# Projecting V of a windowed attention with one matmul per 128 tokens, and placing its pieces by ten DMAs

## The chip, the cores and the metric

The kernel runs on one core of one Trainium2 chip. The metric is device time in microseconds (us) of one execution of the whole program. Three runs of the kernel before took 4420.57, 4421.65 and 4429.21 us; the median is 4421.65 us.

## The reference

Input x has shape 8 x 512 x 128 (batch, tokens, channels). Two parts follow each other.

The first part is one causal attention with 16 heads of 8 channels, then a residual and a layer norm.

The second part is a stack of 6 layers, with a residual and a layer norm at the end. One layer is:

```
x = attn_layer(shift_tokens(x)) + x      # 16 heads of 64, windows of 32 tokens
x = ffn_layer(shift_tokens(x)) + x       # layer norm, W1 (128 x 682), gelu gate, W2 (341 x 128)

attn_layer:
  q, k, v = split(x @ Wqkv)              # Wqkv is 128 x 3072
  q, k = l2norm(q)*qs, l2norm(k)*ks      # then rotary with a scale (xpos)
  for window w: keys/values = window w-1 and window w   (64 tokens)
    sim  = q_w @ keys^T * 8, masked      # a query sees itself and the 32 tokens before it
    out_w = softmax(sim) @ values        # values: 64 tokens x 64
  return out @ Wo
```

The change concerns `v`: how it is projected, and how the 64 values rows of each window come to lie where the last matmul reads them.

## The kernel before, in words

**Tiling.** Six layers times 8 batches are 48 iterations. An iteration is cut into 8 units (u = 0 to 7): 2 halves of the heads (8 heads each, hf = u // 4) times 4 blocks of 128 tokens (j = u % 4). So there are N = 384 units, n = 0 to 383. Everything is in float32; each matmul of the program appears in the trace as two MATMUL instructions.

**The pipeline.** Every engine runs a loop `step(n)`, written out in full, over the same n. In step n the engines work on unit n (projection of q, k, v; norms; rotation), on unit m = n-1 (transposes of k and q, scores, maxima), on m2 = n-2 (softmax, transposed probabilities, product with V) and on m3 = n-3 (transposed output). The feed-forward part and the output projection of the iteration before are spread over the same steps by `ff(n, spot)`; v in that code equals u for the iteration just left. Order within an engine is the order of the code, and engines meet in semaphores; there is no planner.

**TensorE in step n** (lines 1052 to 1136): q and k of unit n (L1067, two matmuls of 512 columns); transposes of the output `on` (L889 through the helper `turn`); V of unit n (L1083); ff(n, 0); transposes of k, then a wait until ScalarE has squared q and k of unit n, then transposes of q (both L889 on `qkr`); transposes of the probabilities `pr` (L889); ff(n, 1); mask (L1112) and scores (L1120); product with V (L1132); ff(n, 2). What ff holds depends on u: mostly one matmul of 512 columns at spot 0 (none at u = 5), for example L1147, L1192 (mean, u = 4) or L1140.

**V before.** Four matmuls per unit (L1083): each takes 64 tokens and the 4 heads of one parity r, and writes 64 partitions by 256 columns; `tile_position` puts them into the left or right half of the array. The result in PSUM (`VB`) is already in two partition halves, one per parity. ScalarE copies each half (L562, two copies of 64 x 512) straight into `vB`.

**The two arrays.** `vA` and `vB` are block-diagonal: a cell c holds, for 4 head pairs, 128 partitions by (2 heads x 64). Partitions 0 to 63 are 64 tokens of the even head, 64 to 127 the same tokens of the odd head; the other two quarters are zeros. `vB` has the cells whose windows start at tokens 64c, `vA` the cells that start 32 tokens earlier. So the block-diagonal product (L1132) uses vA for even windows and vB for odd ones. SyncE's queue (SP) fills `vA` out of `vB` with four DMAs per unit (L329, L330; `windows(n)`), rows of 4 KB. The product in step n+2 waits for these DMAs (L1127).

**ScalarE in step n**: exponential (L511; at u = 7 it comes later, after a gelu); copy and square of q and k (L524, L527); output copy `oT` (L534); the two copies of kT (L546), qT (L549), pT (L554); V (L562); at u = 6 two gelus (L571) follow, at u = 7 one, with table loads.

**VectorE**: sum and reciprocal of the softmax (L730, L733), sum of squares (L746), rotation (L750, L762), maxima and subtraction (L770, L774), scaled output (L782), normalised q and k (L789), and the feed-forward's elementwise work. **GpSimd (POOL)**: sine part (L394), clamp (L402), power -1/2 (L405). Before its first step GpSimd zeroes `vB`'s empty quarters and vA's first cell (L412, L414, L416).

**SP's queue** also loads the next layer's weights between the windows: W1 and W2 (L291, L293) at batch 1, u = 2, of each layer after the first, ahead of that unit's `windows`. TensorE first reads W1 in the same step, at L1180, in ff(n, 2).

Of the kernel before, what the change touches and what calls it, by code (L numbers as in the profile page):

```python
# [30 lines left out]
P = 128  # L31
# [80 lines left out]
    return [(f, v) for f, v in ((it - 2, u + UNITS), (it - 1, u)) if 0 <= f < ITERS and v < LAG]  # L112


def need(eng, sem, value):

    if isinstance(value, int) and value <= 0:
        return
    eng.wait_ge(sem, value)  # L119


def build(nc, x, wq1_d, wk1_d, wv1_d, wqkv_d, qs_d, ks_d, wo_d, lng_d, lnb_d, w1_d, b1_d, w2_d, b2_d,
          rot_d, masks_d, ident_d, parts_d, out):
    with ExitStack() as ctx:
# [31 lines left out]
        mx1 = sb("mx1", [P, NT, H1])  # L156
        p1_vwin = sb("p1_vwin", [P, 2 * GH * T])
        p1 = p1_vwin[:].rearrange("p (a r t) -> p a r t", a=2, r=GH)
        vA, vB = (x[:].rearrange("p (c r d) -> p c r d", r=2, d=D) for x in (qv1, p1_vwin))
        rl1 = sb("rl1", [P, NT * GH])  # L160
        y1 = sb("y1", [P, NT, C])
        bn = sb("bn", [P, NT, 6])
# [108 lines left out]
        def _(sp):  # L271
# [46 lines left out]
                load_x(b)  # L318
            def windows(n):
                j = n % NT  # L320
                sp.wait_ge(v_copied, 2 * n + 2)
                sp.wait_ge(v_zeroed, 3)
                need(sp, pv_done, n - 2)
                need(sp, vwin_in[n % 2], 64 * (n // 2))
                own = 2 * j * HP
                wide = HP * (2 if j < NT - 1 else 1)
                for r in range(2):
                    early, late = slice(64 * r, 64 * r + WIN), slice(64 * r + WIN, 64 * r + 2 * WIN)
                    sp.dma_start(vA[late, own:own + 2 * HP], vB[early, own:own + 2 * HP]).then_inc(vwin_in[n % 2], 16)  # L329
                    sp.dma_start(vA[early, own + HP:own + HP + wide], vB[late, own:own + wide]).then_inc(vwin_in[n % 2], 16)  # L330

            for n in range(N):
                l, b, it, u, hf, j = unit_of(n)
# [23 lines left out]
        def _(pool):  # L357
# [51 lines left out]
            make_table(0)  # L409
            pool.wait_ge(stream_in, 2 * B)  # L410
            pool.wait_ge(tab_done, 1)
            pool.memset(vB[0:64, :, 1, :], 0.0).then_inc(v_zeroed, 1)  # L412
            pool.wait_ge(v_zeroed, 1)
            pool.memset(vB[64:128, :, 0, :], 0.0).then_inc(v_zeroed, 1)  # L414
            pool.wait_ge(v_zeroed, 2)
            pool.memset(vA[:, 0:HP], 0.0).then_inc(v_zeroed, 1)  # L416
            pool.wait_ge(v_zeroed, 3)
            for n in range(N + LAG):
                step(n)
            with pool.Fori(0, B) as b:  # L420
# [5 lines left out]
        def _(act):  # L426
# [86 lines left out]
            def step(n):  # L513
                l, b, it, u, hf, j = unit_of(n)
                m, m2, m3 = n - 1, n - 2, n - 3
                late = u == 7 and n >= 2 * UNITS - 1
                if 0 <= m2 < N and not late:
                    exponential(m2)
                if n < N:

                    act.wait_ge(proj_done, n + 1)
                    need(act, sin_done, n)
                    need(act, cos_done, n)
                    nc.scalar.activation(raw.rearrange("p h d -> p (h d)"), QK.rearrange("p a n -> p (a n)"),  # L524
                                         ACT.Copy).then_inc(raw_done, 1)
                    need(act, red_done, n)
                    nc.scalar.activation(sq.rearrange("p h d -> p (h d)"), QK.rearrange("p a n -> p (a n)"),  # L527
                                         ACT.Square).then_inc(sq_done, 1)
                if 0 <= m3 < N:

                    it3, hf3, j3 = m3 // UNITS, m3 % UNITS // NT, m3 % NT
                    act.wait_ge(ot_done, m3 + 1)
                    need(act, y_half, 2 * it3 - 1 + hf3)
                    nc.scalar.activation(oT[:, hf3 * HP:(hf3 + 1) * HP, j3 * P:(j3 + 1) * P],  # L534
                                         SB_.rearrange("p (h t) -> p h t", t=P), ACT.Copy).then_inc(ot_copied, 1)
                ff(n, 0)
                if 0 <= m2 < N and late:
                    exponential(m2)
                if 0 <= m < N:

                    mj = m % NT
                    act.wait_ge(kt_done, m + 1)
                    need(act, s_done, m)
                    for r in range(2):
                        rows = slice(64 * r, 64 * r + 64)
                        nc.scalar.activation(kT[rows, :, r, PAD + mj * P:PAD + (mj + 1) * P],  # L546
                                             KB[rows, :].rearrange("p (h t) -> p h t", t=P), ACT.Copy).then_inc(kt_copied, 1)
                    act.wait_ge(qt_done, m + 1)
                    nc.scalar.activation(qT[:].rearrange("p h t -> p (h t)"), QK[:, 1, :], ACT.Copy).then_inc(qt_copied, 1)  # L549
                if 0 <= m2 < N:  # L550

                    act.wait_ge(pt_done, m2 + 1)
                    need(act, pv_done, m2)
                    nc.scalar.activation(pT[:].rearrange("p h t -> p (h t)"), QK[:, 0, :], ACT.Copy).then_inc(pt_copied, 1)  # L554
                ff(n, 1)
                if n < N:

                    act.wait_ge(v_done, n + 1)
                    need(act, pv_done, n - 3)
                    for r in range(2):  # L560
                        rows = slice(64 * r, 64 * r + 64)
                        nc.scalar.activation(vB[rows, 2 * j * HP:2 * (j + 1) * HP, r, :],  # L562
                                             VB[rows, :].rearrange("p (c d) -> p c d", d=D), ACT.Copy).then_inc(v_copied, 1)
                ff(n, 2)

            def gelu(f, c, bank):
# [320 lines left out]
        def _(pe):  # L887
# [164 lines left out]
            def step(n):  # L1052
# [23 lines left out]
                    last.then_inc(ot_done, 1)  # L1076
                if n < N:

                    need(pe, v_copied, 2 * n)
                    wv = wqkv[:, 2 * INNER + hf * 512:2 * INNER + (hf + 1) * 512].rearrange("p (h r d) -> p r h d", r=2, d=D)  # L1080
                    for c in range(2):
                        for r in range(2):
                            last = nc.tensor.matmul(VB[64 * r:64 * r + 64, c * HP * D:(c + 1) * HP * D].rearrange("p (h d) -> p h d", d=D),  # L1083
                                                    stream[:, batch(b, at + 64 * c, 64)], wv[:, r],
                                                    start=True, stop=True, tile_position=(0, 64 * r))
                    last.then_inc(v_done, 1)
                ff(n, 0)
                if 0 <= m < N:

# [34 lines left out]
                if 0 <= m2 < N:  # L1124

                    pe.wait_ge(pt_copied, m2 + 1)
                    pe.wait_ge(vwin_in[m2 % 2], 64 * (m2 // 2 + 1))  # L1127
                    need(pe, o_done, m2)
                    for h in range(HP):
                        for w in range(NW):  # L1130
                            v = vB if w % 2 else vA
                            last = nc.tensor.matmul(OB[32 * w:32 * w + 32, h * P:(h + 1) * P], pT[:, h, 32 * w:32 * w + 32],  # L1132
                                                    v[:, (2 * (m2 % NT) + w // 2) * HP + h].rearrange("p r d -> p (r d)"),
                                                    start=True, stop=True, tile_position=(0, 32 * w))
                    last.then_inc(pv_done, 1)
                ff(n, 2)
# [130 lines left out]
```

## Time and profile before

| | us |
|---|---|
| median of 3 runs | 4421.65 |
| profiled execution | 4425.4 |
| its span, first to last instruction | 4423.6 |
| TensorE matmul busy (share) | 4035.3 (91%) |
| VectorE busy | 3644.5 (82%) |
| ScalarE busy | 2961.2 (67%) |
| GpSimd busy | 2827.3 (64%) |
| DMA queue of SP, share of 16 DMA engines | 20.6% |

The profiled execution is one run, 1.8 us longer than its span. Busy means that some instruction of the engine was under way; a matmul's end is modelled. In a timeline a row gives start, duration, engine, line, what it writes and reads, and in brackets how long the engine sat idle before it and which instruction released it. PE is the matmul side of TensorE, PEld its weight loads, DVE VectorE, ACT ScalarE, POOL GpSimd, SPq the DMA issues of SP. Where several equal instructions follow each other, one row stands for them (x8), its duration from the first start to the last end.

### The profile page before, as it was taken

What the parts mean: (1) busy time and instruction counts of PE and PEld (TensorE: products, weight loads), DVE (VectorE), ACT (ScalarE), POOL (GpSimd) and SP (SyncE); (2) the same over time, 40 slices, a digit from 0 to 9 for tenths busy, and PEclk for the clock granted to TensorE, in tenths of its full rate; (3) what the DMA queues carried; (4) which work ended last, traced back from release to release, by engine and by line L of the source; (5) the groups of instructions that cost most, each with busy time, mean ns of one, the idle gap of its engine ahead of it and who ended that gap; (6) DMA issues with size and microseconds to landing.
All of it is one profiled execution on the core that took longest, in us unless ns stands there. A gap on an engine that the chain in (4) does not pass through costs nothing.

```text
span 4423.6 us, 108244 instructions
## 1 busy us (share of the span) xinstructions
PE 4035.3 (91%) x41611; PEld 2422.6 (55%) x41611; DVE 3644.5 (82%) x4816; ACT 2961.2 (67%) x4794; POOL 2827.3 (64%) x1239
## 2 busy tenths in 40 slices
PE   7888779999999999999999999999999999999995
PEld 3444445555555555555555555555555555555553
DVE  5565668888888888888888888888888888888885
ACT  4445456776767677777777767777676777767773
POOL 1000067777777777777777777777777777777772
PEclk9899989999999999999999999999999999999997
DMA  2000012222222222222222222222222222222221
GB/s 60 3 5 5 0 37 53 54 50 52 68 60 52 53 53 50 70 59 52 50 52 61 63 56 55 50 50 67 62 52 51 54 50 69 58 54 50 50 55 33
DMA packets 107722, 218.74 MB, mean 49 GB/s; under 512 B 34550, under 2 KB 51572, under 8 KB 107252
## 3 DMA queue, kind: packets, MB, share of 16 engines
q1 hardware_dynamic: 107252, 212.27, 20.6%
q8 instruction: 319, 5.23, 0.5%
q14 instruction: 151, 1.24, 0.1%
HBM read 21.33 MB, written 2.10 MB: 5 GB/s over the span
## 4 chain that ended last, share of the span: by engine, by line
issue 54%; POOL 44%; PE 1%; ACT 1%; DVE 0%; POOLq 0%; DVEq 0%; ACTq 0%
POOL heads_qk L394 19%; POOL rn L405 13%; POOL cl L402 10%; POOL frs L387 1%; PE banks L1067 0%; POOLq L119 0%; PE banks L1120 0%; ACT heads_qk L527 0%; PE banks L1132 0%; ACT kT L546 0%; POOL tab L378 0%; DVE heads_qk L750 0%; DVE heads_qk L762 0%; ACT qT L549 0%; PE banks L1192 0%
## 5 line engine op out<-in xcount | busy, mean ns | idle before, releaser
L394 POOL TENSOR_TENSOR heads_qk<-heads_qk,tab 128x1024 f32<-128x1024 f32 x384 | 916.1, 2386 | 801.6 <-ACT heads_qk L524 800.8
L405 POOL TENSOR_TENSOR rn<-cl,neghalf 128x16 f32<-128x16 f32 x384 | 1362.1, 3547 | 32.0
L1067 PE MATMUL banks<-wqkv,stream 128*128 128x512 f32 x1536 | 739.3, 604 | 1.6 <-ACT stream L465 1.3
L524 ACT ACTIVATE heads_qk<-banks 128x1024 f32<-128x1024 f32 x384 | 393.1, 1024 | 404.9 <-PE banks L1067 402.9
L746 DVE TENSOR_REDUCE ss<-heads_qk 128x16 f32<-128x1024 f32 x384 | 464.2, 1209 | 236.4 <-ACT heads_qk L527 234.0
L546 ACT ACTIVATE kT<-banks 64x512 f32<-64x512 f32 x768 | 454.5, 592 | 213.1 <-PE banks L889 203.8
L789 DVE TENSOR_TENSOR qkr<-heads_qk,rn 128x1024 f32<-128x1024 f32 x384 | 481.6, 1254 | 109.8 <-POOL rn L405 109.8
L511 ACT ACTIVATE pr<-sm 128x512 f32<-128x512 f32 x384 | 242.0, 630 | 445.5 <-DVE sm L774 445.0
L750 DVE TENSOR_TENSOR heads_qk<-heads_qk,tab 128x1024 f32<-128x1024 f32 x384 | 534.8, 1393 | 0.0
L1120 PE MATMUL banks<-kT,qT 128*32 128x128 f32 x12288 | 415.9, 275 | 112.2 <-ACT qT L549 93.8
L1120 PEld LDWEIGHTS banks<-kT,qT 128*32 128x32 f32 x12288 | 323.9, 109 | 339.9 <-ACT kT L546 339.9
L402 POOL TENSOR_SCALAR cl<-ss 128x16 f32<-128x16 f32 x384 | 463.5, 1207 | 33.5 <-DVE ss L746 33.4
L889 PEld LDWEIGHTS banks<-ident,qkr 128*128 128x128 f32 x3072 | 354.5, 141 | 226.4 <-issue 205.6
L762 DVE TENSOR_TENSOR heads_qk<-heads_qk 128x1024 f32<-128x1024 f32 x384 | 468.8, 1221 | 8.6 <-issue 0.2
L562 ACT ACTIVATE p_vwin<-banks 64x512 f32<-64x512 f32 x768 | 452.0, 589 | 9.3
L1067 PEld LDWEIGHTS banks<-wqkv,stream 128*128 128x128 f32 x1536 | 280.8, 191 | 319.7 <-issue 318.0
L889 PE MATMUL banks<-ident,qkr 128*128 128x128 f32 x3072 | 411.7, 275 | 17.7 <-DVE qkr L789 13.2
L1147 PE MATMUL banks<-oT,wo 128*128 128x512 f32 x768 | 421.0, 631 | 1.1 <-DVE fh L798 1.1
L1083 PE MATMUL banks<-wqkv,stream 128*64 128x256 f32 x3072 | 417.1, 392 | 0.0
L1132 PE MATMUL banks<-qv,pT 128*32 128x128 f32 x6144 | 413.8, 273 | 0.0
L1132 PE MATMUL banks<-p_vwin,pT 128*32 128x128 f32 x6144 | 403.3, 273 | 0.0
L480 ACT ACTIVATE p_vwin<-banks 128x256 f32<-128x256 f32 (+3 forms) x512 | 199.7, 439 | 288.7 <-PE banks L959 286.2
(135 smaller groups left out, 7244.9 us busy)
## 6 DMA issues: line engine op xcount, KB each, us to landing
qv<-p_vwin SPq DMA_DIRECT2D x1344, 128.0 KB, 2.4
qv<-p_vwin SPq DMA_DIRECT2D x192, 64.0 KB, 2.0
wqkv<-in_L_ffn_Wqkv_dram SPq DMA_DIRECT2D x12, 768.0 KB, 5.1
wo<-in_L_ffn_Wo_dram SPq DMA_DIRECT2D x6, 512.0 KB, 4.0
xin<-in_L_attn_x_dram SPq DMA_DIRECT2D x8, 256.0 KB, 2.8
w<-in_L_ffn_W_dram SPq DMA_DIRECT2D x6, 341.0 KB, 3.4
out_dram<-y SPq DMA_DIRECT2D x4, 256.0 KB, 2.3
out_dram<-xin SPq DMA_DIRECT2D x4, 256.0 KB, 2.3
```

Source lines behind the costliest of these rows:

```text
L394: pool.tensor_tensor(qs_.rearrange("p (a h) d -> p a h d", a=2), raw.rearrange("p (a h) d -> p a h d", a=2), tab[:, l % 2, 2 * j + 1, :].r ...
L402: pool.tensor_scalar(cl[:], ss[:], 1e-24, None, ALU.max).then_inc(clamp_done, 1)
L405: pool.tensor_tensor(rn[:], cl[:], neghalf[:], ALU.pow).then_inc(rn_done, 1)
L546: nc.scalar.activation(kT[rows, :, r, PAD + mj * P:PAD + (mj + 1) * P], KB[rows, :].rearrange("p (h t) -> p h t", t=P), ACT.Copy).then_inc ...
L746: nc.vector.tensor_reduce(ss[:], sq, AX.X, ALU.add).then_inc(red_done, 1)
L750: nc.vector.tensor_tensor(qc.rearrange("p (a h) d -> p a h d", a=2), raw.rearrange("p (a h) d -> p a h d", a=2), tab[:, l % 2, 2 * j, :].r ...
L762: nc.vector.tensor_tensor(qc.rearrange("p h (t f) -> p h t f", t=2), qc.rearrange("p h (t f) -> p h t f", t=2), qs_.rearrange("p h (t f) - ...
L789: nc.vector.tensor_tensor(qkr[:], qc, rn[:].unsqueeze(2).broadcast_to([P, 2 * HH, D]), ALU.mult).then_inc(norm_done, 1)
L889: return nc.tensor.transpose(dst, src, ident[:])
L1067: last = nc.tensor.matmul(QK[:, i, :], stream[:, batch(b, at, P)], wqkv[:, i * INNER + hf * 512:i * INNER + hf * 512 + 512], start=True, s ...
L1120: last = nc.tensor.matmul(SB_[32 * w:32 * w + 32, h * P:(h + 1) * P].rearrange("p (r k) -> p r k", r=2), qT[:, h, 32 * w:32 * w + 32], kT[ ...
L1132: last = nc.tensor.matmul(OB[32 * w:32 * w + 32, h * P:(h + 1) * P], pT[:, h, 32 * w:32 * w + 32], v[:, (2 * (m2 % NT) + w // 2) * HP + h] ...
```

## The change

V is projected by one matmul per unit: 128 tokens by 512 columns, on the full array. `VB` then has tokens on its partitions and (parity r, head pair, d) in its columns. ScalarE copies it with one copy of 128 x 512 into a new ring of three buffers `vn`. From `vn`, SP places the pieces of both `vA` and `vB` with ten DMAs per unit (eight where j = 3), 32 or 64 rows of 1 KB each. The layout of a cell changes from (head pair, r, d) to (r, head pair, d), so the product reads its 128 columns as two runs of 64 that lie 1 KB apart. GpSimd zeroes five parts instead of three. The semaphore counts follow.

```diff
+def landed(n):
+    return sum(16 * (8 if k % NT == NT - 1 else 10) for k in range(n, -1, -2))
...
-        vA, vB = (x[:].rearrange("p (c r d) -> p c r d", r=2, d=D) for x in (qv1, p1_vwin))
+        vA, vB = (x[:].rearrange("p (c r h d) -> p c r h d", r=2, h=HP, d=D) for x in (qv1, p1_vwin))
+        vn = sb("vn", [P, 3, 2, HP, D])
...
             def windows(n):
                 j = n % NT
-                sp.wait_ge(v_copied, 2 * n + 2)
-                sp.wait_ge(v_zeroed, 3)
+                sp.wait_ge(v_copied, n + 1)
+                sp.wait_ge(v_zeroed, 5)
                 need(sp, pv_done, n - 2)
-                need(sp, vwin_in[n % 2], 64 * (n // 2))
-                own = 2 * j * HP
-                wide = HP * (2 if j < NT - 1 else 1)
+                need(sp, vwin_in[n % 2], landed(n - 2))
+                done = vwin_in[n % 2]
                 for r in range(2):
-                    early, late = slice(64 * r, 64 * r + WIN), slice(64 * r + WIN, 64 * r + 2 * WIN)
-                    sp.dma_start(vA[late, own:own + 2 * HP], vB[early, own:own + 2 * HP]).then_inc(vwin_in[n % 2], 16)
-                    sp.dma_start(vA[early, own + HP:own + HP + wide], vB[late, own:own + wide]).then_inc(vwin_in[n % 2], 16)
+                    rows, early, late = (slice(64 * r + i, 64 * r + k) for i, k in ((0, 2 * WIN), (0, WIN), (WIN, 2 * WIN)))
+                    sp.dma_start(vA[late, 2 * j, r], vn[0:WIN, n % 3, r]).then_inc(done, 16)
+                    sp.dma_start(vA[rows, 2 * j + 1, r], vn[WIN:3 * WIN, n % 3, r]).then_inc(done, 16)
+                    if j < NT - 1:
+                        sp.dma_start(vA[early, 2 * j + 2, r], vn[3 * WIN:P, n % 3, r]).then_inc(done, 16)
+                    sp.dma_start(vB[rows, 2 * j, r], vn[0:2 * WIN, n % 3, r]).then_inc(done, 16)
+                    sp.dma_start(vB[rows, 2 * j + 1, r], vn[2 * WIN:P, n % 3, r]).then_inc(done, 16)
...
-            pool.memset(vB[0:64, :, 1, :], 0.0).then_inc(v_zeroed, 1)
-            pool.wait_ge(v_zeroed, 1)
-            pool.memset(vB[64:128, :, 0, :], 0.0).then_inc(v_zeroed, 1)
-            pool.wait_ge(v_zeroed, 2)
-            pool.memset(vA[:, 0:HP], 0.0).then_inc(v_zeroed, 1)
-            pool.wait_ge(v_zeroed, 3)
+            for k, part in enumerate((vB[0:64, :, 1], vB[64:128, :, 0], vA[0:64, :, 1], vA[64:128, :, 0], vA[:, 0])):
+                need(pool, v_zeroed, k)
+                pool.memset(part, 0.0).then_inc(v_zeroed, 1)
+            pool.wait_ge(v_zeroed, 5)
...
                     act.wait_ge(v_done, n + 1)
-                    need(act, pv_done, n - 3)
-                    for r in range(2):
-                        rows = slice(64 * r, 64 * r + 64)
-                        nc.scalar.activation(vB[rows, 2 * j * HP:2 * (j + 1) * HP, r, :],
-                                             VB[rows, :].rearrange("p (c d) -> p c d", d=D), ACT.Copy).then_inc(v_copied, 1)
+                    need(act, pv_done, n - 2)
+                    nc.scalar.activation(vn[:, n % 3].rearrange("p r h d -> p (r h d)"), VB, ACT.Copy).then_inc(v_copied, 1)
...
-                    need(pe, v_copied, 2 * n)
+                    need(pe, v_copied, n)
                     wv = wqkv[:, 2 * INNER + hf * 512:2 * INNER + (hf + 1) * 512].rearrange("p (h r d) -> p r h d", r=2, d=D)
-                    for c in range(2):
-                        for r in range(2):
-                            last = nc.tensor.matmul(VB[64 * r:64 * r + 64, c * HP * D:(c + 1) * HP * D].rearrange("p (h d) -> p h d", d=D),
-                                                    stream[:, batch(b, at + 64 * c, 64)], wv[:, r],
-                                                    start=True, stop=True, tile_position=(0, 64 * r))
-                    last.then_inc(v_done, 1)
+                    nc.tensor.matmul(VB.rearrange("p (r h d) -> p r h d", r=2, d=D), stream[:, batch(b, at, P)], wv,
+                                     start=True, stop=True).then_inc(v_done, 1)
...
-                    pe.wait_ge(vwin_in[m2 % 2], 64 * (m2 // 2 + 1))
+                    pe.wait_ge(vwin_in[m2 % 2], landed(m2))
...
-                            last = nc.tensor.matmul(OB[32 * w:32 * w + 32, h * P:(h + 1) * P], pT[:, h, 32 * w:32 * w + 32],
-                                                    v[:, (2 * (m2 % NT) + w // 2) * HP + h].rearrange("p r d -> p (r d)"),
+                            last = nc.tensor.matmul(OB[32 * w:32 * w + 32, h * P:(h + 1) * P].rearrange("p (r d) -> p r d", r=2), pT[:, h, 32 * w:32 * w + 32],
+                                                    v[:, 2 * (m2 % NT) + w // 2, :, h],
                                                     start=True, stop=True, tile_position=(0, 32 * w))
```

## Rows read from the trace of the kernel before

**Rows 1.** The page, part 1: busy time, share and instructions of each engine.

```profile
PE 4035.3 (91%) x41611; PEld 2422.6 (55%) x41611; DVE 3644.5 (82%) x4816; ACT 2961.2 (67%) x4794; POOL 2827.3 (64%) x1239
```

**Rows 2.** Windows: length, busy PE, PEld, DVE, ACT, POOL; clock, DMA share, GB/s.

```profile
1000.00:3900.00 2900.00, 2742.48 (x29290) 1684.07 (x29289) 2519.23 (x3091) 2069.19 (x3182) 2146.91 (x929) 1.00 0.24 56
```

**Rows 3.** Waits in 1000 to 3900 us: waiter and releaser, total, times, longest.

```profile
PEld banks L1120 <- ACT kT L546: 259.4, 296, 1.3
...
ACT kT L546 <- PE banks L889: 153.3, 222, 1.4
```

**Rows 4.** Timeline of a unit with u = 2, TensorE and ScalarE.

```profile
2009.76 0.60 PE L889 MATMUL banks<-ident,on 128*128 128x128 f32 x4
...
2010.29 1.08 PE L1083 MATMUL banks<-wqkv,stream 128*64 128x256 f32 x8
...
2011.30 1.13 PE L1147 MATMUL banks<-oT,wo 128*128 128x512 f32 x2
...
2012.27 1.04 PE L889 MATMUL banks<-ident,qkr 128*128 128x128 f32 x8
...
2012.90 1.21 ACT L546 ACTIVATE kT<-banks 64x512 f32<-64x512 f32 x2 [0.52 <-PE banks L889]
...
2013.14 0.60 PE L889 MATMUL banks<-ident,pr 128*128 128x128 f32 x4
...
2013.58 1.02 PE L1147 MATMUL banks<-oT,wo 128*128 128x512 f32 x2
...
2014.14 0.60 ACT L549 ACTIVATE qT<-banks 128x512 f32<-128x512 f32 x1
2014.44 0.38 PE L1112 MATMUL banks<-maskb,identb 128*128 128x512 bf16 x1
...
2014.88 0.32 PE L1120 MATMUL banks<-kT,qT 128*32 128x128 f32 x4
```

**Rows 5.** Timeline, u = 4, around the mean's matmul.

```profile
2028.27 1.22 DVE L789 TENSOR_TENSOR qkr<-heads_qk,rn 128x1024 f32<-128x1024 f32 x1 [0.56 <-POOL rn L405]
...
2030.12 0.70 DVE L816 TENSOR_TENSOR stream<-banks,stream 64x512 f32<-64x512 f32 x1
...
2030.87 0.30 PEld L1192 LDWEIGHTS banks<-stream,mean_w 128*128 128x128 f32 x2 [0.59 <-DVE stream L816]
```

**Rows 6.** Timeline, u = 5, the squares and the transposes that wait for them.

```profile
2040.16 1.02 ACT L527 ACTIVATE heads_qk<-banks 128x1024 f32<-128x1024 f32 x1
...
2040.59 1.37 PE L889 MATMUL banks<-ident,qkr 128*128 128x128 f32 x8
```

**Rows 7.** Timeline, u = 7, the late exponential.

```profile
2060.28 1.28 ACT L511 ACT_TABLE_LOAD   x1
...
2062.25 0.44 PE L889 MATMUL banks<-ident,pr 128*128 128x128 f32 x2 [1.84 <-ACT pr L511]
```

**Rows 8.** The page, part 5: ScalarE's copies of V.

```profile
L562 ACT ACTIVATE p_vwin<-banks 64x512 f32<-64x512 f32 x768 | 452.0, 589 | 9.3
```

**Rows 9.** The page, part 6: DMA issues, KB each, us to landing.

```profile
qv<-p_vwin SPq DMA_DIRECT2D x1344, 128.0 KB, 2.4
...
w<-in_L_ffn_W_dram SPq DMA_DIRECT2D x6, 341.0 KB, 3.4
```

**Rows 10.** Timeline: two issues of one unit on SP.

```profile
2017.52 0.59 SPq L329 DMA_DIRECT2D qv<-p_vwin  x1
...
2018.15 0.59 SPq L330 DMA_DIRECT2D qv<-p_vwin  x1
```

**Rows 11.** Timeline: W1 of layer 1, issue and first use.

```profile
1304.02 0.58 SPq L291 DMA_DIRECT2D w<-in_L_ffn_W_dram  x1
...
1310.24 1.27 PEld L1180 LDWEIGHTS banks<-lnb,w 128*128 128x128 f32 x12 [0.20 <-issue]
```

**Rows 12.** Timeline: GpSimd at the start of the second part.

```profile
585.29 1.80 POOL L414 MEMSET p_vwin<- 64x2048 f32 x1
...
588.46 2.35 POOL L394 TENSOR_TENSOR heads_qk<-heads_qk,tab 128x1024 f32<-128x1024 f32 x1 [0.79 <-POOL qv L416]
```

## The prediction

> **What bounds the kernel now.** I read the page's busy shares first: TensorE 91%, VectorE 82%, the rest well below [rows 1]. The share is an average over both parts of the program, so next come the windows: in 1000 to 3900 us, inside the layers, TensorE is busy 2742 of 2900 us (95%), VectorE 2519 (87%), at a clock of 1.00, the upper level of 2.4 GHz [rows 2]. These 2900 us hold 296 units, 9.80 us each. TensorE is the bound, but 95% is not 100%, and VectorE is near. So the waits decide which part of a saving on TensorE reaches the end. Two matter. The scores (L1120) wait in every one of the 296 units for ScalarE's kT and qT [rows 3]: in rows 4, qT ends at 14.14 + 0.60 = 14.74 and the scores start at 14.88. And ScalarE's kT waits for TensorE's transposes in 222 of 296 units, 0.69 us on average (6 of the 8 values of u) [rows 3]. There ScalarE's chain is itself started by TensorE, and what TensorE saves ahead of the transposes moves the scores by as much. In the others it does not. So I went through one iteration in the timeline, unit by unit, looking for what each wait hangs on.
>
> **TensorE's saving per unit.** Start to start in rows 4, with the array whole (L889, L1147) or in halves (L1083):
> - transposes of `on` until V: 10.29 - 9.76 = 0.53. The same four instructions ahead of a full-array matmul (pr to L1147): 13.58 - 13.14 = 0.44.
> - V: 11.30 - 10.29 = 1.01. A full-array matmul of 512 columns that follows full-array work: 14.44 - 13.58 = 0.86.
> - the matmul behind V: 12.27 - 11.30 = 0.97, against the same 0.86.
>
> The changed V is such a full-array matmul, so the saving is 0.09 + 0.15 + 0.11 = 0.35 us per unit. Bounds: if V alone counts and it costs the 0.97 of a matmul behind a change of tile shape, 0.04; at most 0.35, as 0.86 is the least row of this size. I take 0.35, because the neighbours of the new V are full-array instructions exactly like those of the L1147 with 0.86. Its right operand is read in runs of 64, as L1083 read it too.
>
> **What of it arrives.** One iteration has 8 units, and there are 48.
> - u = 0, 1, 2: V lies ahead of the k transposes, which kT awaits. ScalarE was idle 0.52 before kT in rows 4; with the transposes 0.35 earlier, kT starts 0.35 earlier, with 0.17 left. All of it arrives: 3 x 0.35 = 1.05.
> - u = 3 and 4: at u = 4 the mean (L1192) waits for L816, which stands behind L789, which waits for GpSimd's power [rows 5]. That chain begins with the projection at u = 3, ahead of both V matmuls. L1192 starts at 30.87, L816 ends at 30.82. TensorE only waits longer here; V of u = 3 and of u = 4 buy nothing, except the 0.1 behind the mean's matmul. 0.1.
> - u = 5: no matmul stands between V and the transposes, and the q transposes wait for the squares: the square ends at 40.16 + 1.02 = 41.18, and the eight instructions take 1.37 instead of 1.04 [rows 6, 4]. The squares hang on the projection, and ScalarE works without a gap from them to kT. 0.
> - u = 6: a gap before kT as at u = 2. 0.35. The gain has to pass ScalarE's two gelus ahead of u = 7's raw copy; they are dense with V's copy, and this is the one place where the shorter copy is needed. Two copies of 589 ns become one; a copy of 128 x 512 takes 0.60 [rows 8, 4]. So 0.58 comes free, more than 0.35. Elsewhere that 0.58 lands in front of a wait and gives nothing.
> - u = 7: TensorE waits 1.84 for the exponential [rows 7], whose ScalarE chain runs from the projection over copy, square, oT, gelu and a 1.28 us table load. V is inside the wait. 0.
>
> Sum per iteration 1.05 + 0.1 + 0.35 = 1.50; times 48 = 72 us gained.
>
> **The DMAs.** Ten issues instead of four. Two issues stand 0.63 us apart [rows 10], so SP issues for 6.3 us in a unit of 9.80. The bytes are the same, 512 KB per unit (4 x 128 before; 2 x (32+64+32+64+64) KB now), in rows of 1 KB instead of 4. The last lands about 0.5 + 9 x 0.63 + 2.4 = 8.6 us after the copy [rows 9, 10]; the product that reads it comes two units later, 2 x 9.80 less about 1 us for what lies between, some 18 us after the copy. Hidden by 9 us; the wait on TensorE never bites. What is behind it on SP: the next windows, with 3.5 us to spare, and the weight loads. The trace has no 1 KB rows between two SBUF places; below, the change costs nothing; above, see the rival.
>
> The Trainium skill (DMA: Bandwidth & Descriptors, section Bandwidth) speaks against this edit: it calls transfers under 64 KB dominated by descriptors and wants them batched to 1 MiB. Four of the ten move 32 KB, six 64 KB. By that rule each piece would still cost its fixed part. Here issues 0.63 us apart land after 2.4 us, so fixed parts overlap; the sum is not changed by the rule, only the rival below.
>
> **W1.** In five layers SP loads W1 right behind `windows` of u = 1. It is issued at 1304.02, lands 3.4 later at 1307.4, and TensorE reads it at 1310.24: 2.8 us of slack [rows 11, 9]. Now six more issues stand before it (6 x 0.63 = 3.8), while the copy of V ends 0.6 sooner and TensorE arrives 0.35 sooner. 3.8 - 0.6 + 0.35 - 2.8 = 0.7 late; between 0 and 3 (the load sharing the queue with the pieces). I take 0.4 x 5 = 2 us.
>
> **The zeros.** Two more memsets of 64 x 2048, 1.80 each, stand before GpSimd's first sine. That sine waited until 588.46, 0.79 behind the last memset, for ScalarE's copy [rows 12], so 3.6 - 0.7 = 2.9, and the first norms hang on it: 3 us, once.
>
> **ScalarE's and TensorE's new waits** (`pv_done` n-2; `v_copied` n) ask for things a step old and cost nothing; behind ScalarE's would stand the gelus.
>
> **The sum.** -72 + 2 + 3 = -67 against the profiled execution of 4425.4: 4358. That execution was 3.75 above the median of the runs, so against the median 4421.65 - 67 = 4355.
>
> **Rivals.**
> 1. All of TensorE's saving arrives: 384 x 0.35 = 134, 4421.65 - 134 + 5 = 4293. For it: TensorE is 95% busy. Against: the waits of rows 5, 6 and 7 hang on chains that start before V.
> 2. Nothing arrives: VectorE, 87% busy and in fixed order, is dense from u = 4 to u = 6, and GpSimd's chain feeds it; saved time comes back as a wait of the `on` transposes or of the scores. 4421.65 + 5 = 4427. For it: the row of L789 waiting for GpSimd [rows 5]. Against: no such wait stands before the scores in u = 0 to 2.
> 3. SP becomes the bound (the slower side). It decides from an issue pitch of 9.80 / 10 = 0.98 us. If pieces of 1 KB rows doubled the pitch to 1.26, a unit would take 12.6: (12.6 - 9.8) x 384 = 1075 more, about 5500. For it: ten issues in a row are not in the trace. Against: the pitch was 0.63 whatever came before it, and the W1 load of 341 KB issues in 0.58 [rows 11].
> 4. The product reads its 128 columns as two runs 1 KB apart. If that slowed it by 0.2 us a unit, 384 x 0.2 = 77 eat the gain. Against: the scores already read kT as two runs of 64.
>
> **Chances.** The forecast 60%; rival 1, 11%; rival 2, 17%, of which 10 within 0.2%, 4 just faster and 3 just slower; rivals 3 and 4 and worse W1 waits 12%, of which 2 end still a little faster and 10 slower. A measurement of this kernel tells 0.2% (9 us) from nothing. Faster 0.77, same 0.10, slower 0.13. The range is 4298 to 4420: from nearly all of the saving to almost none. The likeliest case alone has 4325 to 4385.
>
> **What would show it.** V as two instructions of 128 x 512, about 0.86 start to start; `on` to V 0.44; the matmul behind it 0.86. Iterations of 8 x 9.80 = 78.4 us shrink by 1.5, mostly in u = 0, 1, 2 and 6. The wait of L1192 grows by about 0.6, that of L889 on `pr` by 0.35. SP shows ten issues 0.63 apart, the last landing 9 us ahead of its product. L1180 waits under 1 us in five layers. I am wrong if the scores stop following qT by 0.14, if TensorE waits for the landings, or if V costs 0.97 or more.

## The result and the profile after

The changed kernel takes 4398.22 us (median of 5 runs, 4392.98 to 4403.34), against 4421.65 us for the kernel before in the same comparison. The ratio is 0.9941, 95% interval 0.9927 to 0.9955: 0.6% faster. Forecast were 4355 us, 67 us less; 23 came. The granted clock, averaged over a whole run, was 0.973 to 0.976 in these five runs; in the runs of the kernel before beside later experiments it was 0.982 to 0.987.

The page of the changed kernel (span; busy time; the clock in 40 slices; the costliest V group; the DMAs of V):

```profile
span 4401.5 us, 105367 instructions
...
PE 3960.1 (90%) x39307; PEld 2385.4 (54%) x39307; DVE 3645.0 (83%) x4816; ACT 2739.8 (62%) x4410; POOL 2834.1 (64%) x1241
...
PEclk9998989999999999999999999999999999999997
...
L1085 PE MATMUL banks<-wqkv,stream 128*128 128x512 f32 x768 | 394.0, 595 | 0.0
...
p_vwin<-vn SPq DMA_DIRECT2D x1536, 64.0 KB, 2.1
qv<-vn SPq DMA_DIRECT2D x768, 64.0 KB, 2.1
qv<-vn SPq DMA_DIRECT2D x1344, 32.0 KB, 1.9
```

TensorE has 75 us less matmul time than in [rows 1], but the span is only 22 us shorter. The DMAs land in 1.9 to 2.1 us. The window that answers to [rows 2] (columns as there):

```profile
1000.00:3900.00 2900.00, 2700.39 (x27711) 1665.14 (x27710) 2539.76 (x3117) 1911.26 (x2906) 2166.00 (x937) 0.99 0.23 58
```

TensorE is busy 42 us less in it, and the clock is 0.99, not 1.00. That 0.01 is where I had not looked.

First the part that went as forecast. TensorE's timeline at u = 2, the same stretch as [rows 4] (line numbers have moved: L893 are the transposes, L1085 is V, L1071 the q and k projection):

```profile
2091.58 0.60 PE L893 MATMUL banks<-ident,on 128*128 128x128 f32 x4
2092.02 1.02 PE L1085 MATMUL banks<-wqkv,stream 128*128 128x512 f32 x2
2092.88 1.02 PE L1147 MATMUL banks<-oT,wo 128*128 128x512 f32 x2
2093.74 1.04 PE L893 MATMUL banks<-ident,qkr 128*128 128x128 f32 x8
```

(A float32 matmul shows as two instructions here; a transpose, and the bf16 mask L1112, as one.) Start to start: 0.44, 0.86, 0.86; before 0.53, 1.01, 0.97. So 0.35 us per unit are gone from TensorE, term by term.

What a unit takes from one copy of q and k on ScalarE (L524 before, L531 after) to the next, by u, medians over the iterations from the third on, worked out from the starts of those instructions:

| step from u to u+1 | 0 | 1 | 2 | 3 | 4 | 5 | 6 | 7 | sum |
|---|---|---|---|---|---|---|---|---|---|
| before | 9.68 | 9.68 | 9.68 | 9.68 | 9.92 | 9.04 | 8.83 | 11.72 | 78.23 |
| after, clock up | 9.33 | 9.33 | 9.33 | 9.33 | 10.27 | 9.04 | 8.51 | 11.55 | 76.69 |
| after, 24 iterations of 46 | | | | | | | | 13.0 | |

An iteration with the clock up is 1.54 us shorter; 1.50 was forecast. But at u = 7 the step takes 11.5 to 11.6 us in 22 iterations and 13.0 in 24, with nothing between. Before, all took 11.7. This is one of the 24, TensorE's and ScalarE's rows, and below it the windows over it:

```profile
2053.74 1.28 ACT L518 ACT_TABLE_LOAD   x1
2055.04 0.63 ACT L518 ACTIVATE pr<-sm 128x512 f32<-128x512 f32 x1
...
2055.72 1.00 PE L893 MATMUL banks<-ident,pr 128*128 128x128 f32 x4 [1.99 <-ACT pr L518]
2056.52 1.92 PE L1144 MATMUL banks<-fxn,w 128*128 128x512 f32 x2
...
2058.22 0.63 PE L1112 MATMUL banks<-maskb,identb 128*128 128x512 bf16 x1
...
2058.79 1.31 PE L1120 MATMUL banks<-kT,qT 128*32 128x128 f32 x32
```

```profile
2052.00:2054.00 2.00, 1.73 (x10) 0.94 (x8) 1.36 (x3) 1.98 (x4) 2.00 (x1) 1.00 0.33 82
2054.00:2056.00 2.00, 0.28 (x2) 0.28 (x3) 1.68 (x2) 1.99 (x3) 1.92 (x3) 0.97 0.34 82
2056.00:2058.00 2.00, 2.00 (x6) 1.01 (x5) 1.69 (x3) 1.95 (x5) 2.00 (x1) 0.50 0.00 0
2058.00:2060.00 2.00, 2.00 (x38) 1.18 (x40) 0.75 (x1) 0.37 (x1) 0.50 (x1) 0.67 0.06 16
2060.00:2062.00 2.00, 2.00 (x39) 1.32 (x32) 1.79 (x3) 0.38 (x1) 0.00 (x0) 1.00 0.40 98
```

TensorE stands for 1.99 us waiting for the exponential, as in [rows 7]; then the granted clock is 0.50 of full speed, the lower level of 1.2 GHz, for some 3 us. L1144 takes 1.92 us there. Four iterations on, at the same place, the clock stays up and the two instructions of L1144 take the usual 1.02:

```profile
2368.99 1.02 PE L1144 MATMUL banks<-fxn,w 128*128 128x512 f32 x2
2369.86 0.38 PE L1112 MATMUL banks<-maskb,identb 128*128 128x512 bf16 x1
```

The 24 falls cost 35 us over the fastest such step: half of the gain.

### The profile page after: what moved, and what is told of

Same layout as the page of the kernel before. It is cut to its first block, busy times and chain, and to the rows that moved or that the text cites. A ratio compares the mean times of both kernels' runs of the same rounds, so it can differ in the third digit from the quotient of the medians.

```text
span 4401.5 us, 105367 instructions
## 1 busy us (share of the span) xinstructions
PE 3960.1 (90%) x39307; PEld 2385.4 (54%) x39307; DVE 3645.0 (83%) x4816; ACT 2739.8 (62%) x4410; POOL 2834.1 (64%) x1241
## 2 busy tenths in 40 slices
DMA packets 282822, 224.97 MB, mean 51 GB/s; under 512 B 68343, under 2 KB 275829, under 8 KB 282357
## 3 DMA queue, kind: packets, MB, share of 16 engines
q1 hardware_dynamic: 282356, 218.70, 19.6%
## 4 chain that ended last, share of the span: by engine, by line
issue 54%; POOL 44%; PE 1%; ACT 1%; DVE 0%; POOLq 0%; DVEq 0%; ACTq 0%
POOL heads_qk L403 19%; POOL rn L414 13%; POOL cl L411 10%; POOL frs L396 1%; PE banks L1071 0%; POOLq L124 0%; PE banks L1120 0%; ACT heads_qk L534 0%; PE banks L1132 0%; ACT kT L553 0%; DVE heads_qk L754 0%; POOL tab L387 0%; DVE heads_qk L766 0%; ACT qT L556 0%; PE banks L1192 0%
## 5 line engine op out<-in xcount | busy, mean ns | idle before, releaser
L1071 PE MATMUL banks<-wqkv,stream 128*128 128x512 f32 x1536 | 739.9, 604 | 1.8 <-ACT stream L472 1.3
L531 ACT ACTIVATE heads_qk<-banks 128x1024 f32<-128x1024 f32 x384 | 392.9, 1023 | 400.6 <-PE banks L1071 395.9
L793 DVE TENSOR_TENSOR qkr<-heads_qk,rn 128x1024 f32<-128x1024 f32 x384 | 481.9, 1255 | 142.4 <-POOL rn L414 140.6
L1120 PE MATMUL banks<-kT,qT 128*32 128x128 f32 x12288 | 431.8, 282 | 110.7 <-ACT qT L556 93.9
L1120 PEld LDWEIGHTS banks<-kT,qT 128*32 128x32 f32 x12288 | 334.5, 112 | 352.5 <-ACT kT L553 326.8
L893 PEld LDWEIGHTS banks<-ident,qkr 128*128 128x128 f32 x3072 | 358.3, 141 | 256.7 <-issue 214.4
L1071 PEld LDWEIGHTS banks<-wqkv,stream 128*128 128x128 f32 x1536 | 280.7, 190 | 320.7 <-issue 319.0
L893 PE MATMUL banks<-ident,qkr 128*128 128x128 f32 x3072 | 409.0, 274 | 38.7 <-DVE qkr L793 19.4
L1147 PE MATMUL banks<-oT,wo 128*128 128x512 f32 x768 | 406.9, 612 | 2.5 <-DVE fh L802 2.5
L1085 PE MATMUL banks<-wqkv,stream 128*128 128x512 f32 x768 | 394.0, 595 | 0.0
L534 ACT ACTIVATE heads_qk<-banks 128x1024 f32<-128x1024 f32 x384 | 391.1, 1019 | 0.0
```

The source lines that it names most:

```text
L793: nc.vector.tensor_tensor(qkr[:], qc, rn[:].unsqueeze(2).broadcast_to([P, 2 * HH, D]), ALU.mult).then_inc(norm_done, 1)
L893: return nc.tensor.transpose(dst, src, ident[:])
L1071: last = nc.tensor.matmul(QK[:, i, :], stream[:, batch(b, at, P)], wqkv[:, i * INNER + hf * 512:i * INNER + hf * 512 + 512], start=True, s ...
L1120: last = nc.tensor.matmul(SB_[32 * w:32 * w + 32, h * P:(h + 1) * P].rearrange("p (r k) -> p r k", r=2), qT[:, h, 32 * w:32 * w + 32], kT[ ...
```

## Experiments

Each is told against the kernel before as timed beside it. Falls are counted at u = 7 (46 steps, from the second iteration on) in the profiled execution: the step is over 0.4 us longer than the kernel's own shortest, and the trace shows the granted clock at 0.50 in it.

Five of the 46 steps are unlike the others. In them GpSimd also computes the next layer's table (`tab`), and VectorE's product `qkr` takes 3.4 us beside it instead of 1.2; in the changed kernel TensorE waits 1.4 us for `qkr` there and only 0.35 for `pr`. 41 alike steps remain.

**The doubled matmul: filling the wait.** In the changed kernel, ahead of the transposes of `pr`:

```diff
+                if u == 7 and n >= 2 * UNITS - 1:
+                    pe.wait_ge(gelu_done, (it - 1) * NF + 2)
+                    nc.tensor.matmul(F1, w1[:, 0:P], fxn[:], start=True, stop=True)
                 if 0 <= m2 < N:
                     pe.wait_ge(exp_done, m2 + 1)
```

> The changed kernel, in which the up-projection matmul L1144 of u = 7 is also done once more, ahead of the transposes of the probabilities, into the same bank, where TensorE otherwise waits 2 us for the exponential; the second time overwrites it. Theory A (clock): in the changed kernel that wait has grown from 1.84 to 1.99 us of idle time, and behind it the granted clock falls to 0.5 in 24 of 47 iterations, which makes the step from u = 7 to u = 0 13.0 us instead of 11.6 (34 us in all). With 0.86 us of work in the wait the clock stays; all 47 steps take 11.5 to 11.6; time 4398 - 34 = 4364, clock back to about 0.984. Theory B: the clock falls for another reason (less TensorE work on the whole, or the ten DMAs), and falls as often as before: 4398, half the steps at 13.0.

Measured: 4362.90 us beside 4427.13, ratio 0.9867 (0.9848 to 0.9886). No fall in 46; the steps take 11.55 to 11.56 us, and 11.7 in the five with the table. TensorE's timeline at u = 7, the extra matmul second:

```profile
1418.17 1.04 PE L893 MATMUL banks<-ident,qkr 128*128 128x128 f32 x8
1419.04 1.02 PE L1102 MATMUL banks<-fxn,w 128*128 128x512 f32 x2
1421.19 0.66 PE L893 MATMUL banks<-ident,pr 128*128 128x128 f32 x4 [1.13 <-ACT pr L518]
1421.69 1.02 PE L1147 MATMUL banks<-fxn,w 128*128 128x512 f32 x2
```

A wait of 1.13 us is left behind it, and L1147, the matmul that took 1.92 us above, takes 1.02. Work whose result is thrown away makes the kernel some 35 us faster. That the low clock took half of the saving is shown.

**The same matmul moved, not doubled.**

```diff
+                late = u == 7 and n >= 2 * UNITS - 1
+                if late:
+                    ff(n, 1)
                 if 0 <= m2 < N:
                     ...
-                ff(n, 1)
+                if not late:
+                    ff(n, 1)
```

> The changed kernel with that matmul moved rather than doubled: at u = 7 ff(n, 1) stands ahead of the transposes of the probabilities. Theory A: as in e1_twice, 4364, since the scores behind still wait for qT (ScalarE), 1.95 us after the exponential, so that the moved 0.86 us itself buys nothing. Theory B: 4398 or, if the moved 0.86 us counted by itself, 4398 - 47 x 0.5 = 4375 with half of the steps still 1.4 us longer than the others.

Measured: 4386.85 beside 4427.13, ratio 0.9909 (0.9890 to 0.9928); 13 falls. Neither theory: fewer falls, not none. (Three more stretches of low clock lie at u = 2, see "W1 first".) TensorE's wait for `pr` is cut, but the 0.86 us of work that left the place behind it opens the wait for qT there. Waits in 1000 to 3900 us of this kernel:

```profile
PE banks L1124 <- ACT qT L556: 103.4, 113, 0.9
...
PE banks L893 <- ACT pr L518: 37.4, 33, 1.1
```

The changed kernel has 68.8 us in 75 and 67.1 in 37 in these two groups. The idle time is divided, not removed.

**The move in the kernel before.** The same diff on the kernel before.

> The kernel before with the same move. Theory A: the clock never fell there at u = 7, and the scores hang on qT, so nothing changes: 4421 within 5 us. Theory B (the move itself shortens the step): 10 to 40 us faster.

Measured: 4433.41 beside 4427.13, ratio 1.0012 (1.0002 to 1.0022): the move buys nothing, and brings 3 falls where there were none.

**A longer wait in the kernel before.** One ScalarE copy more ahead of the late exponential:

```diff
+        spare = sb("spare", [P, 2 * P])
...
                 if 0 <= m2 < N and late:
+                    nc.scalar.activation(spare[:], masks[:, 4 * WIN:4 * WIN + 2 * P], ACT.Copy)
                     exponential(m2)
```

> The kernel before, with a ScalarE copy of 128 x 256 into a spare tile ahead of the late exponential, which lengthens TensorE's wait at u = 7 by about 0.27 us (V, the arrays and the DMAs as before). Theory A (the length of that wait decides): the step grows from 11.72 to 12.0 everywhere, 13 us in all, and in some or all of the 46 iterations the clock falls behind it for another 1.4 us: 4421 + 13 + (33 to 66) = 4467 to 4500, the clock under 0.98. Theory B (the clock falls because of less TensorE work or of the DMAs): no fall; 4421 + 13 = 4434.

Measured: 4447.48 beside 4427.13, ratio 1.0053 (1.0036 to 1.0070). Steps of 12.01, 4 falls. This is 20 us below theory A's range, and 4 falls look few for a wait of 2.13 us, longer than the changed kernel's 1.99; "What sorts the steps" below has the reason. So I asked for more of it, with two copies of 128 x 512 into tiles that are free there:

```diff
                 if 0 <= m2 < N and late:
+                    for to in (fdg[:].rearrange("p t c -> p (t c)"), fsq[:]):
+                        nc.scalar.activation(to, rot[:, 0:4, :].rearrange("p a d -> p (a d)"), ACT.Copy)
                     exponential(m2)
```

> The kernel before with two ScalarE copies of 128 x 512 ahead of the late exponential, into tiles that nobody reads between; the wait at u = 7 grows by some 1.0 us, where e5_before_longer's 0.29 gave a step of 12.01 and few falls. If the length of the wait works on the clock by itself: steps of 12.7 without a fall, and more falls than with e5_before_longer (about 3 in 46), 10 to all of 46 at 14.1; time 4421 + 46 + (14 to 66). If it does not (the falls of the changed kernel come from its having less matmul work elsewhere): few or none, 4421 + 46 = 4467.

Measured: 4507.32 beside 4425.10, ratio 1.0190 (1.0175 to 1.0206). 21 falls, to 14.1 and 14.2 from 12.75. V, the arrays and the DMAs are those of before here: a longer wait alone brings the falls. The weight load's wait for `pr`, this kernel's (36 times), against 72.9 us in 37 before:

```profile
PEld banks L891 <- ACT pr L511: 107.7, 36, 3.1
```

**V in halves.** The changed kernel with TensorE's part taken back:

```diff
-                    nc.tensor.matmul(VB.rearrange("p (r h d) -> p r h d", r=2, d=D), stream[:, batch(b, at, P)], wv,
-                                     start=True, stop=True).then_inc(v_done, 1)
+                    for r in range(2):
+                        for c in range(2):
+                            last = nc.tensor.matmul(VB[64 * c:64 * c + 64, r * HP * D:(r + 1) * HP * D].rearrange("p (h d) -> p h d", d=D),
+                                                    stream[:, batch(b, at + 64 * c, 64)], wv[:, r],
+                                                    start=True, stop=True, tile_position=(0, 64 * c))
+                    last.then_inc(v_done, 1)
```

> The changed kernel with V projected by four matmuls of 64 tokens x 256 columns in the two halves of the array, as before, into the same layout; the single copy, the ring and the ten DMAs stay. It takes away TensorE's 0.35 us per unit alone. If that is the whole gain, and TensorE's wait at u = 7 is short again: the steps return to 9.68, 9.92, 9.04, 8.83, 11.7 us with the clock up, and the rest of the change shows its own price: 4422 + 3 (zeros) + 5 (W1) = 4430. If the single copy or the DMAs helped by themselves: below 4420. If the DMAs cost more than W1's wait: above 4436.

Measured: 4425.43 beside 4420.71, ratio 1.0009 (1.0000 to 1.0019). All steps are back at 9.68, 9.92, 9.04, 8.83 and 11.72, and no fall is left at u = 7 (one stretch of low clock lies at u = 2, behind the wait for W1). This settles three things: the whole gain is TensorE's; the single copy, the ring, the ten DMAs, W1 and the zeros together cost 0 to 8 us; and the ten DMAs do not bring the clock down at u = 7.

**A matmul in the wait at u = 4.** The changed kernel, with work in a wait elsewhere:

```diff
+                        nc.tensor.matmul(F1, ident[:], rot[:, 0:4, :].rearrange("p a d -> p (a d)"), start=True, stop=True)
                         pe.wait_ge(y_added, 2 * f + 2)
```

> The changed kernel with one extra matmul of 512 columns (identity times a constant, into the bank that the mean's matmul overwrites next) at u = 4, where TensorE waits 0.65 us for L820; three units ahead of the wait at u = 7, which stays as it was (1.99 us). Theory A1 (only what lies at and just around the wait of u = 7 decides whether the clock falls there): half of the iterations still take 13.0 us at u = 7, and the time stays at 4398 or rises by 46 x 0.2. Theory A2 (TensorE's idle time over several units decides, the waits of u = 4 and u = 5 among them): the falls go, and the time comes to 4364 + 46 x 0.2 = 4373.

Measured: 4391.24 beside 4425.10, ratio 0.9936 (0.9920 to 0.9951); 19 falls instead of 24. The time is that of the changed kernel (0.9941) within the intervals, so this is theory A1: filling a wait three units earlier does not take the falls away, as filling the wait at u = 7 did. 19 against 24 is no effect of the edit, as the next paragraph shows.

**What sorts the steps.** In the traces the granted clock changes only at evenly spaced times, and the iterations drift against them. I took each of the 41 alike waits at u = 7 and asked whether such a time lies within it:

| kernel | wait, us | none within: fell | one within: fell |
|---|---|---|---|
| before | 1.84 | 0 of 20 | 0 of 21 |
| V in halves | 1.84 | 0 of 9 | 0 of 32 |
| changed | 1.99 | 24 of 24 | 0 of 17 |
| changed, matmul at u = 4 | 1.99 | 19 of 20 | 0 of 21 |
| before, longer | 2.13 | 2 of 2 | 1 of 39 |
| before, longer still | 2.87 | 2 of 2 | 17 of 39 |
| changed, matmul doubled | 1.13 | 0 of 29 | 0 of 12 |
| changed, matmul moved | 1.13, then 0.94 for qT | 7 of 20 | 6 of 21 |

(In the two longer kernels one and two of the five steps with the table fell as well.) In the changed kernel and in the one with the matmul at u = 4 this sorts the steps but for one. It also tells why "longer" had only 4 falls: 39 of its 41 waits have such a time within them. So a number of falls depends on how the iterations happen to lie, and 24 against 19, or 4, does not rank two kernels. None at all, in any place, is a difference.

**W1 first.** The moved matmul, and the load of W1 and W2 ahead of the windows of u = 1:

```diff
-                if l and b == 1 and u == 2:
+                if l and b == 1 and u == 1:
                     sp.wait_ge(down_done, it - 1)
                     load_ff(l)
```

> e2_up_first, with the load of W1 and W2 put ahead of the windows of u = 1 instead of behind them. In the changed kernel L1180 waits for W1 in five layers and that step is 0.6 to 1.6 us longer than the other steps gained (5 us in all). Theory (SP's queue made it late): those five go, 5 us less than e2_up_first. Rival (the load itself is slower among the pieces of V): no change, as the load then still lands late.

Measured: 4391.82 beside 4420.71, ratio 0.9935 (0.9917 to 0.9952). As a time this says nothing, because falls went from 13 to 16. The steps say it: the mean at u = 2 is 9.46, against 9.57 in the changed kernel and 9.70 in the moved one; the median is 9.33 in all, and 0.13 of the mean is L1180's own work (before: 9.81 and 9.68). That is 11 us less than in the moved kernel, 6.0 of them the wait itself, which is gone: SP's queue had made W1 late. The rest was low clock. In three of the five layers of the moved kernel the clock fell behind this wait too, far from u = 7. One of them, TensorE's rows and two windows (columns as in [rows 2]):

```profile
3781.84 1.33 PE L1184 MATMUL banks<-lnb,w 128*128 128x1 f32 x12 [1.34 <-DMA w<-in_L_ffn_W_dram]
3783.97 3.58 PE L1071 MATMUL banks<-wqkv,stream 128*128 128x512 f32 x4
```

```profile
3780.00:3782.00 2.00, 0.66 (x22) 0.42 (x13) 1.94 (x4) 0.14 (x1) 2.00 (x1) 1.00 0.71 235
3784.00:3786.00 2.00, 2.00 (x4) 0.95 (x3) 1.49 (x7) 0.00 (x0) 0.00 (x0) 0.50 0.16 35
```

The kernels with the matmul doubled, with V in halves and with the matmul at u = 4 have one such fall each, the changed kernel none. In the changed kernel W1's issue and first use:

```profile
1304.16 1.19 SPq L297 DMA_DIRECT2D w<-in_L_ffn_W_dram  x1
...
1308.14 1.33 PE L1180 MATMUL banks<-lnb,w 128*128 128x1 f32 x12 [0.74 <-DMA w<-in_L_ffn_W_dram]
```

**The zeros.** The kernel of the last run, with vA's three zero parts on VectorE (the semaphore counts and GpSimd's shorter loop left out):

```diff
+            for k, part in enumerate((vA[0:64, :, 1], vA[64:128, :, 0], vA[:, 0])):
+                need(dve, va_zeroed, k)
+                nc.vector.memset(part, 0.0).then_inc(va_zeroed, 1)
```

> e6_w1_first, with vA's three zero parts written by VectorE, which is idle for 8 us there, and only vB's two by GpSimd as before. Theory (the memsets held up the first sine): 2 to 4 us less than e6_w1_first. Rival: hidden, no change.

Measured: 4386.26 beside 4420.71, ratio 0.9914 (0.9895 to 0.9934), with 19 falls. By the times inconclusive. From the last ScalarE instruction of the first part to the copy of q and k of unit 16 it is 152.5 us, against 153.5 in the run before it: 1 us. The last run below makes the same edit on the kernel with the doubled matmul, and there it is 152.5 against 155.3: 2.8 us. So the zeros cost 1 to 3 us, and this measure does not tell the expected 2 to 4 from less.

**Another order at u = 7.** On top of it, kT and qT ahead of the gelu and the exponential on ScalarE; on TensorE (the two bodies, moved into functions, left out):

```diff
+                if late:
+                    ff(n, 1)
+                    scores()
+                    ff(n, 2)
+                    probabilities()
+                else:
+                    probabilities()
+                    ff(n, 1)
+                    scores()
```

> e7_zeros with another order at u = 7: ScalarE copies kT and qT ahead of the gelu and the late exponential; TensorE does both up-projection matmuls and the scores ahead of the transposes of the probabilities; VectorE's softmax sum stands behind the subtraction. If the step at u = 7 hangs on the chain exponential, kT, qT, scores: it falls from 11.6 to about 10.8, 47 x 0.8 = 38 us, 4315 to 4325. Rival (the product with V, which now comes last behind an exponential 1.8 us later, and VectorE's sum take its place): no gain, within 10 us of e7_zeros.

Measured: 4348.40 beside 4420.71, ratio 0.9841 (0.9821 to 0.9862): with the next run the fastest of all, but not for the reason given. The step falls to 11.36, 0.2 us and not 0.8; the product with V, now last, waits 0.69 us for pT. Of the 38 us against the kernel it is built on, 31 are falls that went (19 to none), 9 the shorter step, and 3 the step at u = 0 behind the table. Its waits at u = 7 are short ones:

```profile
2030.06 1.08 PE L1123 MATMUL banks<-kT,qT 128*32 128x128 f32 x32 [0.50 <-ACT qT L557]
...
2032.49 0.66 PE L901 MATMUL banks<-ident,pr 128*128 128x128 f32 x4 [0.29 <-ACT pr L520]
```

Five steps take 13.0 us and cost 8 us of this again. They are not falls: they are the five with GpSimd's table, and the clock stays at 1.00 (two windows over one of them):

```profile
1332.44 2.35 POOL L389 TENSOR_TENSOR tab<-rot,qks 128x1024 f32<-128x1024 f32 x1
1332.50 3.37 DVE L801 TENSOR_TENSOR qkr<-heads_qk,rn 128x1024 f32<-128x1024 f32 x1 [0.87 <-POOL rn L416]
1335.92 1.10 PE L901 MATMUL banks<-ident,qkr 128*128 128x128 f32 x8 [1.42 <-DVE qkr L801]
```

```profile
1332.00:1338.00 6.00, 4.58 (x20) 2.17 (x18) 5.50 (x3) 3.76 (x6) 6.00 (x3) 1.00 0.27 66
1338.00:1344.00 6.00, 4.53 (x73) 2.77 (x73) 5.63 (x8) 4.65 (x7) 5.13 (x3) 1.00 0.01 3
```

**Both.** That kernel with the doubled matmul ahead of the scores:

> e8_late, with the up-projection matmul of u = 7 done twice, as in e1_twice, ahead of the scores. e8_late's steps at u = 7 have a median of 11.36 and a mean of 11.51, so 0.15 x 46 = 7 us are left in stretches of low clock. Clock theory: these go, mean 11.4, 7 us below e8_late (ratio to before 0.9825). Rival: the doubled matmul delays the scores, since only 0.9 us of wait stands before them; 0 to 20 us slower than e8_late.

Measured: 4350.60 beside 4425.10, ratio 0.9840 (0.9827 to 0.9853); step 11.37, no fall, and the same five steps of 13.0 us. Nothing gained, nothing lost. The expectation took those five for low clock, from their length alone; the clock is up in them, so there was nothing to win back. This run says nothing for or against the clock theory.

**The doubled matmul, W1 and the zeros together:**

> e1_twice together with W1's load ahead of the windows of u = 1 and vA's zeros by VectorE. The parts are independent, so they add: e1_twice's ratio 0.9867, less 5 us for W1 and 1 to 3 for the zeros: 0.985, about 4355. Rival: W1's and the zeros' gains are refilled by waits, 4363.

Measured: 4358.91 beside 4425.10, ratio 0.9852 (0.9837 to 0.9867), no fall. The ratio is the expected one (0.985), but its interval touches the 0.9867 of the doubled matmul alone; the mean step at u = 2, 9.46 against 9.59 there, shows W1's part.

## Why the prediction was wrong

- **TensorE's saving per unit, 0.35 us** (0.09 + 0.15 + 0.11): right in every term. The third term is the matmul behind V, which the Trainium skill would lead one to look for (TensorEngine Tiling (Array Packing), section Key Properties: changing the tiling mode drains TensorE); here a change between halves and the whole array costs 0.09 to 0.11 us each way in [rows 4], and both are gone after.
- **What of it arrives, 1.50 us per iteration**: right, 1.54. The steps of u = 0, 1, 2 and 6 shrank by 0.35, 0.35, 0.35 and 0.32; u = 3 gained 0.35 and u = 4 lost it at L1192, whose wait on the matmul side grew to 0.64. That the sum came so close is part luck: the 0.1 forecast for u = 3 and u = 4 did not come, and u = 7 gave 0.17 where 0 was forecast. In the kernel before, V ended at 2029.65 + 1.08 = 2030.73 and L1192 started 0.14 later [rows 5]; the second fence is the changed kernel:

```profile
2029.65 1.08 PE L1083 MATMUL banks<-wqkv,stream 128*64 128x256 f32 x8
```

```profile
2024.81 0.30 PEld L1192 LDWEIGHTS banks<-stream,mean_w 128*128 128x128 f32 x2 [1.47 <-DVE stream L820]
2024.81 1.13 PE L1192 MATMUL banks<-stream,mean_w 128*128 128x512 f32 x2 [0.64 <-DVE stream L820]
```

- **Times 48**: about 47. The first iteration, with no feed-forward work beside it, has steps of 8.61 us that did not change, and the second gained 1.16. 2 us less gain.
- **u = 7: "V is inside the wait. 0."** This is the step that failed. It is true of the wait, which the saving left in place (it grew from 1.84 to 1.99 us; 0.35 more was forecast), and false of what followed for TensorE's clock. I read the clock once, as 1.00 in [rows 2], and carried it over as a constant. Behind the longer wait, with less matmul work next to it, the clock fell in 24 of 46 iterations: +35 us. A longer wait alone is enough for falls, as the kernel before with longer waits shows; whether the missing 0.35 us of work had a part beside the longer wait was not tried. With this term the sum would have been -67 + 35 = -32 and the forecast 4421.65 - 32 = 4390.
- **W1, 2 us**: 5; TensorE waited about 1 us in each of five layers, not 0.4. The working itself had given 0.7, and 0.4 was taken without a reason. **The zeros, 3 us**: the first sine came 3 us later, and 2 of them reached the next copy of q and k.
- **Not foreseen**: in five iterations the step at u = 0 is 0.6 us longer than its neighbours (9.95 against 9.33), 3 us; they are the ones behind GpSimd's table for the next layer. The trace shows VectorE's `qkr` (L793) at 3.37 us beside the table instead of 1.22, and in the run with another order at u = 7 the excess is gone from u = 0 and stands at u = 7; a kernel without the table beside it was not tried.
- **The DMAs**: right. Issues 0.63 us apart, no wait on them but W1's. Rival 3 is out, rival 4 too: the product with V has the same 1.01 us per unit. Rival 1 does not hold even with the clock up, since the sum of steps is 1.54 and not 8 x 0.35 = 2.8. Rival 2 holds only for u = 3 and u = 4, as the forecast had it.

The account from the third iteration on, in the two profiled executions: -1.54 x 46 = -71, falls +35, W1 +5, u = 0 +3, together -28; their difference over that stretch is -26. The start adds 2 for the zeros, and the first part, which the change does not touch, was 2 us longer in the profiled execution (it differs by up to 11 us between the profiled executions here).

**What stays open.** Every fall counted here lies behind a wait of TensorE, but the wait's length alone does not decide. With 1.84 us none fell, wherever the wait lay; with 1.99 all but one fell that had none of those times within (43 of 44); with the matmul moved, 1.13 us and then 0.94 us more for qT brought 13 falls, and 1.13 alone with it doubled none. The table under "What sorts the steps" has no rule for the moved kernel's two waits, nor for the waits of 2.87 us that had such a time within: 17 fell and 22 did not.

## What to carry over

When a change takes work from TensorE, look at where it already waits, and ask whether the clock will stay up behind that wait; the saving can be given back there at half speed. A count of the step lengths by position, with medians and the separate peaks, finds this at once, where the mean clock (1.00 to 0.99) hardly shows it. Then look at the clock inside the long steps: five steps of 13.0 us that I took for low clock by their length had it up. Then fill the wait: with work that can be moved without opening another wait, or with a matmul that nobody reads.

## What was not expected of the hardware

- A wait of 2 us on TensorE, in a kernel with TensorE busy for 90% of the span, was enough for the granted clock to go to 0.50 for about 3 us, in 24 of 41 otherwise equal iterations: all those in which none of the evenly spaced times at which the clock changes lay within the wait. With a wait of 1.84 us it did so in none; 0.86 us of useless matmul inside the wait kept it at full speed in all 46.
- The issue of a DMA on SP took 0.59 us for 32 or 64 rows of 1 KB as for 32 rows of 4 KB, and its landing 1.9 to 2.1 us against 2.4; 282822 packets instead of 107722 left the DMA engines' share at 19.6%, against 20.6% before.
